# Centring and averaging in two passes of split operands; the first norm's exponentials a slot later

**Profiler page.** One profiled execution on the slowest core, in us unless ns is written; L12 is line 12 of the kernel. 1 busy time (PEld: TensorE's weight loads), 2 busy tenths in 40 slices (PEclk: granted clock), 3 DMA queues, 4 the chain that ended last, 5 costly groups with the idle time before them and its releaser, 6 DMA issues. The chain is left out here.

```text
span 3003.5 us, 60555 instructions
## 1 busy us (share of the span) xinstructions
PE 2900.8 (97%) x19562; PEld 2247.1 (75%) x19562; DVE 2208.2 (74%) x7475; ACT 2102.7 (70%) x6241; POOL 1680.9 (56%) x2754
## 2 busy tenths in 40 slices
PE   5999999999999999999999999999998699999999
PEld 4777777777777777777777777777776377777778
DVE  4788888888877888888788888877886455555554
ACT  3777777777777777777777777777775466666664
POOL 4778787666766666667666666766666101111000
PEclk9999999999999999999999999999999799999999
DMA  2000000000000000000000000000001000000000
GB/s 63 8 9 9 9 9 7 1 1 22 1 2 1 1 2 1 22 2 1 1 2 1 1 1 1 1 2 1 2 1 29 1 8 8 8 4 8 8 8 12
DMA packets 23129, 21.16 MB, mean 7 GB/s; under 512 B 3754, under 2 KB 19746, under 8 KB 22818
## 3 DMA queue, kind: packets, MB, share of 16 engines
q1 hardware_dynamic: 20770, 13.10, 1.5%
q0 software_dynamic: 2048, 4.20, 0.9%
HBM read 13.09 MB, written 4.19 MB: 6 GB/s over the span
## 5 line engine op out<-in xcount | busy, mean ns | idle before, releaser
L437 POOL TENSOR_SCALAR lay_probs<-lay_probs,lay_inverse 128x256 f32<-128x256 f32 (+1 forms) x2048 | 883.4, 450 | 641.0 <-DVE lay_inverse L699 624.7
L890 ACT ACTIVATE lay_probs<-lay_probs,lay_least 128x256 f32<-128x256 f32 (+1 forms) x2048 | 903.4, 442 | 455.5 <-DVE lay_least L690 455.5
L690 DVE CUSTOM_DVE_ANT_0 lay_probs<-lay_ps_unit,lay_mask 128x256 f32<-128x256 f32 (+1 forms) x2048 | 589.5, 353 | 55.9 <-PE lay_ps_unit L497 55.2
L709 DVE COPY lay_probsT<-lay_ps_unit 128x512 f32<-128x512 f32 x512 | 350.5, 685 | 108.8 <-PE lay_ps_unit L522 107.5
L497 PEld LDWEIGHTS lay_ps_unit<-lay_K,lay_Q 64*128 64x128 f32 x4096 | 333.7, 187 | 122.0 <-issue 92.0
L497 PE MATMUL lay_ps_unit<-lay_K,lay_Q 64*128 64x256 f32 (+1 forms) x4096 | 409.1, 337 | 2.8 <-DVE lay_probsT L709 1.0
L890 ACT ACTIVATION_READ_ACCUMULATOR lay_probs<-lay_probs,lay_least 128x1 f32 x2048 | 382.4, 187 | 0.0
L409 POOL TENSOR_TENSOR lay_O_lo<-lay_O,lay_O_hi 128x512 fp32r<-128x512 f32 x256 | 330.2, 1290 | 0.7 <-ACT lay_O_hi L910 0.7
L427 POOL TENSOR_TENSOR lay_hidden_lo<-lay_hidden,lay_hidden_hi 128x512 fp32r<-128x512 f32 x256 | 323.6, 1285 | 7.5 <-ACT lay_hidden_hi L883 7.5
L541 PE MATMUL lay_ps_head<-lay_probsT,lay_V 128*64 128x256 f32 x2048 | 321.0, 392 | 0.9 <-DVE lay_probsT L709 0.9
L1305 PEld LDWEIGHTS fus_ps_y<-all_expert_w,fus_hidden 128*128 128x128 f32 x2048 | 266.5, 191 | 20.5
(11 more groups left out here) (271 smaller groups left out, 6374.4 us busy)
## 6 DMA issues: line engine op xcount, KB each, us to landing
out<-fus_total SPq DMA_DIRECT2D x16, 256.0 KB, 2.2
first_raw<-in_L_tok_W SPq DMA_DIRECT2D x8, 256.0 KB, 4.9
first_raw_q<-in_L_tok_Wq SPq DMA_DIRECT2D x4, 256.0 KB, 2.7
first_raw_k<-in_L_tok_Wk SPq DMA_DIRECT2D x4, 256.0 KB, 3.0
first_raw_v<-in_L_tok_Wv SPq DMA_DIRECT2D x4, 256.0 KB, 3.8
first_raw_o<-in_L_tok_Wo SPq DMA_DIRECT2D x4, 256.0 KB, 4.6
all_expert_w<-in_L_ffn_w SPq DMA_DIRECT2D x1, 1024.0 KB, 5.3
all_expert_w<-in_L_ffn_w SPq DMA_DIRECT2D x8, 128.0 KB, 4.7
```

The source lines that it names most:

```text
L437: gp.tensor_scalar(probs[k % 2][:, a:b], probs[k % 2][:, a:b], inverse[k % 2][:, q:q + 1], 1.0, ALU.mult, ALU.mult)\
L690: dve.tensor_tensor_reduce(out=probs[k % 2][:, a:b], in0=unit_ps[k % 2][h][:, own:own + width], in1=mask[:, 2 * P - width:2 * P], scale=SC ...
L709: dve.tensor_copy(probsT[k % 2][:, 0:4 * P], unit_ps[k % 2][0][:, :]).then_inc(turned_out[0], 1)
L890: act.activation(own, own, ACT.Exp, bias=least[k % 2][:, q:q + 1], scale=-1.0, accum_out=sums[k % 2][:, q:q + 1]).then_inc(exped, 1)
```

**Timings so far.**

| what | us |
|---|---|
| time, median of 3 runs | 3000.04 (2999.3 to 3001.55) |
| the profiled execution, time / span | 3005.27 / 3003.5 |
| busy over the span: PE, ACT, DVE, POOL | 2900.8, 2102.7, 2208.2, 1680.9 |
| 2350 to 2400: PE, ACT, DVE, POOL busy (clock) | 34.46, 26.33, 22.05, 7.55 (0.75) |
| 2600 to 2700: PE, ACT, DVE, POOL busy (clock) | 97.56, 66.24, 57.64, 11.74 (1.00) |
| one pair: end of the first norm's squares, start of its averaging product | 2627.03, 2631.18 |
| one pair: ACT without idle time, gelu's table load to a rectification's end | 2601.86 to 2612.36 |

**Reference program.**

```python
h = _L0_tok_ref(x, ...)                                   # embedding, 4 layers of attention and FFN
h = h + _L0_attn_ref(_layernorm(h), ln_w, ln_b, ...)      # norm inside again, W_in, conv, scan, gelu gate, W_out
h = h + _L0_ffn_ref(_layernorm(h), gate_w, gate_b, w1, b1, w2, b2)

def _layernorm(x, w, b, eps=1e-05):
    mu = jnp.mean(x, axis=-1, keepdims=True)
    var = jnp.mean(jnp.square(x - mu), axis=-1, keepdims=True)
    return (x - mu) * jax.lax.rsqrt(var + eps) * w + b
```

**Modification.** The centring and averaging matrices become float32r. The operands of the four products (the residual twice, the squares twice) are split by GpSimd into a float32r part and a float32r remainder, each by a copy and a subtraction, and each product becomes two passes into the same bank. The first pair's first split is made by ScalarE and VectorE. The first norm's exponentials move from step 1 to step 2, the multiplication to x2 and x1 on VectorE from the head of slot 2 to its end, and the scaling to X from the end of slot 2 to the head of slot 3 on ScalarE.

```diff
 
-        centre = pool.sbuf("centre", [P, P])
-        mean = pool.sbuf("mean", [P, P])
+
+        centre = pool.sbuf("centre", [P, P], F32R)
...
         bias_re = pool.sbuf("bias_re", [P, 1])
+        h1_hi, h1_lo, h2_hi, h2_lo, sq1_hi, sq1_lo, sq2_hi, sq2_lo = (
+            pool.sbuf(name, [P, PAIR], F32R)
...
@@ -1260,8 +1270,34 @@
             gp.iota(rank_i[:, :].rearrange("p (t e) -> p t e", e=E), pattern=[[0, T], [-1, E]], base=E,
                     channel_multiplier=0).then_inc(ranked, 1)
 
+            casts = [0]
+
+            def split(x, hi, lo, done):
+                casts[0] += 1
+                gp.tensor_copy(hi[:, :], x).then_inc(hi_cast, 1)
+                gp.wait_ge(hi_cast, casts[0])
+                gp.tensor_tensor(lo[:, :], x, hi[:, :].bitcast(F32), ALU.subtract).then_inc(done, 1)
+
             for s in range(SLOTS):
                 for p, k in steps(s):
+                    if k == 0:
+                        gp.wait_ge(squares1, p + 1)
+                        if p >= 1:
+                            gp.wait_ge(variances1, p)
+                        split(squared1[:, :], sq1_hi, sq1_lo, sq1_split)
+                    if k == 6 and p + 1 < PAIRS:
+                        gp.wait_ge(centred1, p + 1)
+                        split(columns(hT, (p + 1) * PAIR, PAIR), h1_hi, h1_lo, h1_split)
+                    if k == 9:
+                        gp.wait_ge(h_made, p + 1)
+                        if p >= 1:
+                            gp.wait_ge(centred2, p)
+                        split(columns(hT, p * PAIR, PAIR), h2_hi, h2_lo, h2_split)
+                    if k == 11:
+                        gp.wait_ge(squares2, p + 1)
+                        if p >= 1:
+                            gp.wait_ge(variances2, p)
+                        split(squared2[:, :], sq2_hi, sq2_lo, sq2_split)
                     if k == 2:
                         gp.wait_ge(x1_made, p + 1)
                         h = columns(hT, p * PAIR, PAIR)
...
@@ -1319,18 +1355,20 @@
                 last.then_inc(started, 1)
 
             def step(p, k):
-                h = columns(hT, p * PAIR, PAIR)
                 if k == 0:
                     if p == 1:
                         pe.wait_ge(x1_made, 1)
                     if p >= 2:
                         pe.wait_ge(X2_made, p - 1)
-                    pe.matmul(centre_ps[:, :], centre[:, :], h, start=True, stop=True).then_inc(centred1, 1)
+                    pe.wait_ge(h1_split, p + 1)
+                    pe.matmul(centre_ps[:, :], centre[:, :], h1_hi[:, :], start=True, stop=False)
+                    pe.matmul(centre_ps[:, :], centre[:, :], h1_lo[:, :], start=False, stop=True).then_inc(centred1, 1)
                 if k == 1:
                     if p >= 1:
                         pe.wait_ge(product_made, p)
-                    pe.wait_ge(squares1, p + 1)
-                    pe.matmul(even_ps[:, :], mean[:, :], squared1[:, :], start=True, stop=True).then_inc(variances1, 1)
+                    pe.wait_ge(sq1_split, p + 1)
+                    pe.matmul(even_ps[:, :], mean[:, :], sq1_hi[:, :], start=True, stop=False)
+                    pe.matmul(even_ps[:, :], mean[:, :], sq1_lo[:, :], start=False, stop=True).then_inc(variances1, 1)
                 if k == 3:
                     if p >= 1:
                         pe.wait_ge(h_made, p)
...
@@ -1362,14 +1400,16 @@
                         pe.wait_ge(x1_made, p + 2)
                     else:
                         pe.wait_ge(X2_made, p)
-                    pe.wait_ge(h_made, p + 1)
-                    pe.matmul(centre_ps[:, :], centre[:, :], h, start=True, stop=True).then_inc(centred2, 1)
+                    pe.wait_ge(h2_split, p + 1)
+                    pe.matmul(centre_ps[:, :], centre[:, :], h2_hi[:, :], start=True, stop=False)
+                    pe.matmul(centre_ps[:, :], centre[:, :], h2_lo[:, :], start=False, stop=True).then_inc(centred2, 1)
                 if k == 12:
                     if p + 1 < PAIRS:
                         pe.wait_ge(gelued, p + 2)
                         pe.wait_ge(v_made, 2 * p + 4)
-                    pe.wait_ge(squares2, p + 1)
-                    pe.matmul(odd_ps[:, :], mean[:, :], squared2[:, :], start=True, stop=True).then_inc(variances2, 1)
+                    pe.wait_ge(sq2_split, p + 1)
+                    pe.matmul(odd_ps[:, :], mean[:, :], sq2_hi[:, :], start=True, stop=False)
+                    pe.matmul(odd_ps[:, :], mean[:, :], sq2_lo[:, :], start=False, stop=True).then_inc(variances2, 1)
                 if k == 14:
                     pe.wait_ge(logs2, p + 1)
                     pe.wait_ge(X2_made, p + 1)
...
@@ -1421,6 +1461,7 @@
 
         @block.scalar
         def _(act):
+            act.activation(h1_hi[:, :], columns(hT, 0, PAIR), ACT.Copy).then_inc(hi_made, 1)
             act.wait_ge(made, 5)
 
             def step(p, k):
...
@@ -1435,17 +1476,12 @@
                     for n in (1, 0):
                         act.activation(log1[n][:, :], even_ps[:, :], ACT.Ln, bias=eps_of[n][:, :],
                                        scale=1.0 + n * eps).then_inc(logs1, 1)
+                if k == 2:
                     if p >= 1:
                         act.wait_ge(x1_made, p)
                     for m, n in enumerate((1, 0)):
                         act.wait_ge(logs1, 2 * p + m + 1)
                         act.activation(inverse1[n][:, :], log1[n][:, :], ACT.Exp, scale=-0.5).then_inc(inverses1, 1)
-                if k == 2:
-                    act.wait_ge(x2_made, p + 1)
-                    if p >= 1:
-                        act.wait_ge(projected, p)
-                    act.activation(X[:, :], x2[:, :], ACT.Identity, bias=weights.norm_b[:, :],
-                                   scale=weights.norm_w[:, :]).then_inc(X_made, 1)
                 if k == 3:
                     act.wait_ge(projected, p + 1)
                     if p >= 1:
...
@@ -1487,8 +1523,18 @@
                         act.wait_ge(started, p - 1)
                     act.activation(routeT[p % 2][:, :], start_ps[:, 0:P], ACT.Copy).then_inc(routeT_made, 1)
 
+            def make_X(p):
+                act.wait_ge(x2_made, p + 1)
+                if p >= 1:
+                    act.wait_ge(projected, p)
+                act.activation(X[:, :], x2[:, :], ACT.Identity, bias=weights.norm_b[:, :],
+                               scale=weights.norm_w[:, :]).then_inc(X_made, 1)
+
             for s in range(SLOTS):
                 u = s - LEAD
+                for p, k in steps(s):
+                    if k == 3:
+                        make_X(p)
                 if has_unit(u):
                     e = u % E
                     for f in range(FS):
...
@@ -1499,7 +1545,7 @@
                                        bias=b1_col[:, e * FS + f:e * FS + f + 1]).then_inc(hidden_out, 1)
                 for p, k in steps(s):
                     step(p, k)
-                if s == 2:
+                if s == 3:
...
@@ -1529,15 +1575,6 @@
 
             def ahead(p, k):
 
-                if k == 2:
-                    dve.wait_ge(inverses1, 2 * p + 1)
-                    if p >= 1:
-                        dve.wait_ge(X_made, p)
-                    dve.tensor_tensor(x2[:, :], centre_ps[:, :], inverse1[1][:, :], ALU.mult).then_inc(x2_made, 1)
-                    dve.wait_ge(inverses1, 2 * p + 2)
-                    if p >= 1:
-                        dve.wait_ge(h_added, p)
-                    dve.tensor_tensor(x1[:, :], centre_ps[:, :], inverse1[0][:, :], ALU.mult).then_inc(x1_made, 1)
                 if k == 5:
                     dve.wait_ge(Bv_made, 3 * p + 1)
                     dve.tensor_tensor(drive_c[:, :], Bv[:, :], cos_flat, ALU.mult).then_inc(cos_made, 1)
@@ -1561,6 +1598,15 @@
 
             def behind(p, k):
 
+                if k == 2:
+                    dve.wait_ge(inverses1, 2 * p + 1)
+                    if p >= 1:
+                        dve.wait_ge(X_made, p)
+                    dve.tensor_tensor(x2[:, :], centre_ps[:, :], inverse1[1][:, :], ALU.mult).then_inc(x2_made, 1)
+                    dve.wait_ge(inverses1, 2 * p + 2)
+                    if p >= 1:
+                        dve.wait_ge(h_added, p)
+                    dve.tensor_tensor(x1[:, :], centre_ps[:, :], inverse1[0][:, :], ALU.mult).then_inc(x1_made, 1)
                 if k == 3:
                     dve.wait_ge(projected, p + 1)
                     if p >= 1:
...
@@ -1630,8 +1676,12 @@
                         op0=ALU.mult, op1=ALU.add).then_inc(y_added, 1)
 
             dve.tensor_scalar(centre[:, :], ident[:, :], 1.0 / P, None, ALU.subtract).then_inc(made, 1)
-            dve.memset(mean[:, :], 1.0 / P).then_inc(made, 1)
+            dve.wait_ge(hi_made, 1)
+            dve.tensor_tensor(h1_lo[:, :], columns(hT, 0, PAIR), h1_hi[:, :].bitcast(F32), ALU.subtract)\
+               .then_inc(h1_split, 1)
             dve.memset(ones[:, :], 1.0).then_inc(made, 1)
```

(21 more changed lines are left out.)

**Forecast.** TensorE was taken as the bound, busy 97.56 of 100 us. 27 us gained in the steady part, less about 8 us lost in filling with about 1.5 us back, gave about -20 us: 2980 us, range 2965 to 2997.

**After the run.** The edit saved 0.79% of the run time.

| | before | after |
|---|---|---|
| time, median, us | 3000.13 (2999.30 to 3001.55) | 2977.58 (2974.16 to 2979.11) |
| ratio, 95% interval | | 0.9921 [0.9909, 0.9934] |
| the traced execution, time / span, us | 3005.27 / 3003.5 | 2979.11 / 2977.3 |
| one pair in the steady part, us | 39.70 | 37.58 |
| busy share of the span: PE, ACT, DVE, POOL | 97, 70, 74, 56% | 97, 71, 74, 61% |

The kernel is 22.6 us faster. A pair's length is the distance from one pair's first averaging product to the next pair's, over 13 distances (before 2392.96 to 2909.08, after 2396.40 to 2884.97). The traced execution of before took 5 us more than its median, so the two spans differ by 26.2 us where the medians differ by 22.6; sums over the whole run go by the medians, unless they are said to be by the traces.

What follows compares the result with a forecast made beforehand.

Steps and rivals of the forecast that it cites:

- 27 us gained in the steady part: Steady part of the last stage: 1.8 us saved per pair, over some 15 full pairs.
- Each split product saves 0.40 us: Four centring and averaging products on TensorE: two passes of 0.23 us replace 0.86 us, 1.6 us per pair.
- The wait behind the exponentials goes: First norm: with the exponentials a slot later, TensorE's 1.22 us wait for the first late rectification should go.
- About 1 us per pair comes back as a new wait for ScalarE: Two slots later, ScalarE's gapless work from gelu to rectification makes TensorE wait about 1 us, leaving 1.8 us per pair.
- GpSimd has room: GpSimd waits 20 us for x1 per pair; the first norm's averaging can bear a split's 2.6 us.
- The second norm's averaging, which was feared to wait for its split: Way to the slower side: 1 to 1.5 us per pair, with routing stretched too, 3008 us; slower given 0.09.
- The feared stretching of VectorE's routing chain: Way to the slower side: splits stretch it 1 to 1.5 us per pair, with the averaging's wait 3008 us; slower 0.09.
- The filling: While the pipeline fills: three splits on the first pair's chain, one at the start, cost about 8 us; 1.5 back.
- the price of a split: On GpSimd, each split was taken as two operations of about 1.29 us, 2.6 us together.

**Why the prediction was right.**

It said 2980 us, 2965 to 2997: 27 us gained in the steady part, 6.5 us net lost while the pipeline fills. Measured 2977.58 us: by the traces 14 pairs gain 2.12 us each, 29.6 us, and 22.6 us by the medians, so about 7 us are lost outside the steady part (by the traces alone 3.4: their spans differ by 26.2 us). The main cause is the shorter pair, 37.58 us instead of 39.70, and neither part of the change makes it alone: with the split products alone a pair took 38.53 us (1.17 less), with the new order alone 38.44 us (1.26 less), together 2.12 less.

- **Each split product saves 0.40 us.** Right: from the start of the products ahead to the second pass behind, 1.99 us before and 1.59 after. For four products this is 1.60 us.
- **The wait behind the exponentials goes.** Right, and worth more than the 1.22 us of its label, which the prediction took. From the start of the expert products ahead to the late pass it was 2634.33 to 2636.60, 2.27 us, where an undisturbed slot has 0.81 us: TensorE lost 1.46 us.
- **About 1 us per pair comes back as a new wait for ScalarE.** The place and the cause were right. By the same distances this wait cost 0.24 us before (2610.78 to 2611.83) and 0.94 us after (2638.84 to 2640.59), so 0.70 us were added; the second centring product also starts about 0.2 us late, on VectorE's x1. Together the two losses, 0.92 us, are close to the 1 us forecast. 1.60 + 1.46 - 0.70 - 0.22 = 2.14 us, where the pair shows 2.12 and the prediction had 1.8: most of what it lacked is the 0.24 us by which the first wait cost more than its label. That the wait is for ScalarE's work was shown by cutting two of its copies there to 8 of 512 columns: the wait fell to 0.2 us, the pair to 36.75 us and the time to 2967.18 us. In that stretch one of the four products' savings is spent: with the splits alone ScalarE's wait grew from 0.2 to about 0.6 us.
- **GpSimd has room.** Right: with all splits made but float32 products run, a pair took 38.45 us, as with the order alone. The second norm's averaging, which was feared to wait for its split, starts at 2633.45 in the pair shown, 0.63 us after that split has ended. The feared stretching of VectorE's routing chain is visible in a single operation (one comparison took 0.49 us instead of 0.19) and costs a pair nothing that the sum above would show. GpSimd's product with the scan state took 1.78 us, where its operations of that size elsewhere took 1.28, and it starts 0.04 us after VectorE's own product of two SBUF tiles. The Trainium skill says so too (SBUF — State Buffer, Who interferes with whom): a VectorE instruction with two SBUF inputs contends with a GpSimd instruction that reads SBUF, and the order of issue decides which of them is blocked; the trace agrees, with 1.78 us beside 1.28 for the later one.
- **The filling.** It was to lose 6.5 us: four splits, three of them on the first pair's chain and one at the start, for about 8 us, less 1.5 for the shorter products. The sum was near, the reason only partly right. The step that failed is the price of a split, "two operations of about 1.29 us": the cast of the squares took 0.61 us. With the first two pairs left unsplit the kernel took 2972.74 us against 2976.82 for the changed kernel beside it, so the splits cost the filling 4.1 us, not 6.5. The prediction had no term for TensorE's clock, which differs between these two as well (over 2350 to 2400 us it was 0.83 without those splits and 0.67 with them); how the 4.1 us divide between the splits' length and the clock is open.
- **What else is lost outside the steady part is open.** By the medians the new order alone gained 14.6 us where 14 x 1.26 = 17.6 were due, as if it lost 3 us; but that run's interval is 11 to 21 us, and the traces show no such loss. From the last product of the stage ahead to the third pair's first averaging it is 77.70 us before, 76.09 with the new order alone, 75.88 with the first two pairs unsplit, and 80.97 and 81.12 in two traces of the changed kernel. By these the order gains some 1.6 us there and the splits cost about 5. There is only one trace of before, 5 us above its median, so whether the filling lost 3 us or 7 is not settled, and that its forecast came so near is in part luck.

On top of the new order the split products bring little: the order alone, at 2986.24 us, gained 14.6 us and the whole change 22.6, so eight more GpSimd operations in every pair go for some 8 us.

Table loads are a large part of ScalarE's stretch: three of 1.28 us, at 2630.79, 2633.84 and 2635.90 in the pair shown, 3.84 of the 10.81 us from 2629.04 to the rectification at 2639.85 for which TensorE waits. No run took one of them out. The Trainium skill (ScalarE: Activation LUTs, What ACT_TABLE_LOAD costs) gives 1283 ns for the load, which the trace repeats, and about 1380 ns more to drain at each switch. The trace does not agree with the second: a rectification ends at 2633.82, the load starts at 2633.84 and the logarithm behind it at 2635.14.

**What to carry to other kernels.**

Where one engine is nearly full and another has long unbroken stretches, read a saving slot by slot: a shorter product gives its time only in the slots that its own engine ends, and in the others it lengthens a wait for the engine that does. Price a wait by the distance between starts and compare it with an undisturbed slot; the label on a row was 1.22 us where 1.46 were lost. Work moved to an idle engine was free in the steady part here and was not hidden where the pipeline fills, so the first iterations may deserve the old path: here that was worth 4.1 us.

**What the runs showed of the hardware.**

- GpSimd casts 128x512 from float32 to float32r in 0.61 us and subtracts two such tiles in 1.29 us; where it began during VectorE's subtraction of two SBUF tiles (1.76 us), the cast took 1.07 us.
- In the filling TensorE's granted clock goes between 0.50 and 1.00 (1.2 and 2.4 GHz) several times. Over 2350 to 2400 us it was 0.67 with split products and 0.83 with the first two pairs' products whole, and the same convolution took 4.43 us and 2.74 us. TensorE's busy time in that stretch, 32.04 and 35.85 us, does not explain it alone: with ScalarE's two copies cut it was 30.85 us, and the clock 0.75.
